# Windowed attention on eight cores: both banks of a PSUM pair read at once, one by ScalarE and one by VectorE

**Trace summary.** The page is one execution under the profiler, slowest core; times in us unless marked ns, Lnnn a source line. Parts: engine busy times, 40 slices in busy tenths (PEclk is TensorE's granted clock), DMA queues, the critical chain, the costliest instruction groups (busy, mean ns, idle before and its releaser), DMA issues.

```text
span 651.1 us, 33172 instructions; the slowest of 8 cores (644.8 to 651.1 us)
## 1 busy us (share of the span) xinstructions
PE 540.0 (83%) x14696; PEld 402.8 (62%) x14696; DVE 419.8 (64%) x812; ACT 391.8 (60%) x773; POOL 353.7 (54%) x366
## 2 busy tenths in 40 slices
PE   0038789999989999899989999988899689998875
PEld 0014566766766676576676677676576566775764
DVE  3754776766876676576676677677476465775650
ACT  0025487676667667567657767657467376666542
POOL 0000666656755756656665666666466456655761
PEclk9999999999999999999999999999899899999986
DMA  8962565655555556565563556555546455563530
GB/s 231 320 206 50 94 113 100 113 113 116 78 110 123 83 105 96 94 119 110 85 126 91 88 116 113 117 79 106 115 60 98 95 83 112 84 91 95 72 55 14
DMA packets 45903, 69.51 MB, mean 107 GB/s; under 512 B 6208, under 2 KB 43072, under 8 KB 45760
## 3 DMA queue, kind: packets, MB, share of 16 engines
q1 hardware_dynamic: 44064, 66.08, 54.0%
q10 hardware_dynamic: 1696, 1.31, 0.8%
HBM read 24.90 MB, written 4.72 MB: 45 GB/s over the span
## 4 chain that ended last, share of the span: by engine, by line
issue 49%; POOL 38%; DMA 5%; PE 4%; ACT 1%; DVE 1%; POOLq 1%; SPq 0%; ACTq 0%; DVEq 0%
POOL e_in L329 18%; POOL probs L347 12%; POOL e_half L339 8%; DMA k_sb<-x_ch 5%; PE ring L588 1%; ACT v_tok L394 1%; DVE stats L460 1%; PE ring L675 1%; PE ring L573 1%; PE ring L599 1%; POOLq L207 0%; SPq L285 0%; PE pt_ps L640 0%; PE ring L658 0%; ACT e_sb L412 0%
## 5 line engine op out<-in xcount | busy, mean ns | idle before, releaser
L329 POOL TENSOR_TENSOR e_in<-s_pos,row_max 128x512 f32<-128x512 f32 x144 | 154.2, 1092 | 105.4 <-DVE row_max L515 105.3
L599 PE MATMUL ring<-xn,w_qkv 64*64 64x192 f32 x3072 | 167.2, 333 | 21.9 <-ACT o_sb L432 10.2
L347 POOL TENSOR_TENSOR probs<-e_sb,row_inv 128x512 f32<-128x512 f32 x144 | 147.2, 1044 | 59.1 <-DVE row_inv L532 59.1
L599 PEld LDWEIGHTS ring<-xn,w_qkv 64*64 64x64 f32 x3072 | 102.2, 133 | 88.0 <-ACT o_sb L432 38.5
L496 DVE COPY k_sb<-ring 128x384 f32<-128x384 f32 x192 | 97.4, 548 | 87.8 <-PE ring L599 87.7
L412 ACT ACTIVATE e_sb<-e_in 128x512 f32<-128x512 f32 x144 | 90.7, 631 | 86.2 <-POOL e_in L329 86.1
L339 POOL TENSOR_TENSOR e_half<-e_sb 128x256 f32<-128x256 f32 x72 | 52.5, 730 | 119.0 <-ACT e_sb L412 119.0
L432 ACT ACTIVATE o_sb<-ring 128x512 f32<-128x512 f32 x144 | 78.2, 595 | 61.0 <-PE ring L658 60.3
L385 ACT ACTIVATE q_sb<-ring 128x384 f32<-128x384 f32 x192 | 84.0, 495 | 30.7 <-PE ring L599 30.3
L658 PE MATMUL ring<-pt_sb,v_sb 64*64 64x64 f32 x4608 | 88.2, 221 | 14.1 <-issue 10.1
L420 ACT ACTIVATE pt_sb<-pt_ps 128x512 f32<-128x512 f32 x144 | 85.2, 592 | 15.4 <-PE pt_ps L640 15.2
(11 more groups left out here) (32 smaller groups left out, 230.5 us busy)
## 6 DMA issues: line engine op xcount, KB each, us to landing
v_sb<-v_tok SPq DMA_DIRECT2D x384, 96.0 KB
k_sb<-x_ch SPq DMA_DIRECT2D x18, 512.0 KB, 9.0
x_in<-x_steps SPq DMA_DIRECT2D x48, 192.0 KB, 5.3
res<-x_out SPq DMA_DIRECT2D x24, 192.0 KB, 5.0
out<-y_sb SPq DMA_DIRECT2D x24, 192.0 KB, 4.1
w_qkv<-wkv ACTq DMA_DIRECT2D x2, 256.0 KB, 10.5
w_qkv<-wq ACTq DMA_DIRECT2D x2, 128.0 KB, 8.9
pos_raw<-pos ACTq DMA_DIRECT2D x2, 128.0 KB, 7.5
```

Source lines behind the costliest of these rows:

```text
L329: pool.tensor_tensor(e_in[:, w], s_pos[:, w], row_max[:, w, :, None].broadcast_to([P, HEADS, L]), ALU.subtract).then_inc(sub_made, 1)
L347: pool.tensor_tensor(probs[:, par, :, w, :], e_sb[:, par, w], row_inv[:, par, w, :, None].broadcast_to([P, HEADS, L]), ALU.mult).then_inc( ...
L599: last = mm(banks_of(use)[st][w * DH:(w + 1) * DH, i * SET_TOK:(i + 1) * SET_TOK], w_qkv[r, col:col + DH], xn[r, step % 2, w * SET_TOK:(w ...
```

**Timings so far.**

- median of 3 runs: 652.12 us (649.8 to 672.51)
- profiled execution: 652.86 us, span of its slowest core 651.1 us
- busy over the span: TensorE: 540.0 us, 83%
- VectorE: 419.8 us, 64%
- ScalarE: 391.8 us, 60%
- GpSimd: 353.7 us, 54%
- busy in the stretch from 200 to 500 us: TensorE: 273.64 us
- VectorE / ScalarE / GpSimd in that stretch: 204.45 / 202.22 / 183.67 us
- mean granted TensorE clock of that stretch: 0.99

**Computes.**

```python
def _L0_conv_ref(x, Wq, Wkv, Wo, bo, pos_emb):
    x = jnp.roll(x, shift=(-4, -4), axis=(1, 2))
    x_inp = x.reshape(nw, 64, 64)                 # nw windows, 64 tokens, 64 channels
    q = x_inp @ Wq
    k, v = jnp.split(x_inp @ Wkv, 2, axis=-1)
    ...                                           # to heads; q times DH ** -0.5
    sim = jnp.einsum('bhid,bhjd->bhij', q, k) + pos_emb
    attn = jax.nn.softmax(sim, axis=-1)
    out = jnp.einsum('bhij,bhjd->bhid', attn, v).reshape(nw, 64, 512)
    out = out @ Wo + bo
    ...
    return jnp.roll(out, shift=(4, 4), axis=(1, 2))
# _gn: group norm over 32 groups of 2 channels, over a whole image
return x + _L0_conv_ref(_gn(x), Wq, Wkv, Wo, bo, pos_emb)
```

**Change tried.** Before, one engine reads both banks of a pair: ScalarE for q, v and o, VectorE for k. After, ScalarE reads bank 0 and VectorE bank 1 of every pair of q, k, v and o, and a pair is free when both have counted. In VectorE's program the new read of o stands between the adding of the positions and the row maxima, and its first read of a part stands ahead of the adding of the positions. The output's read stays with VectorE alone and counts for two.

```diff
+READERS = 2
 def wait_banks(eng, use):
-    wait(eng, free_of(use), use_of[use] // PAIRS)
+    wait(eng, free_of(use), READERS * (use_of[use] // PAIRS))
 def wait_read(eng, use):
-    wait(eng, free_of(use), use_of[use] // PAIRS + 1)
+    wait(eng, free_of(use), READERS * (use_of[use] // PAIRS + 1))
+def part_place(use, st):
+    kind, step, n = use
+    bank = banks_of(use)[st]
+    if kind == "v":
+        return v_tok[:, step % 2, :, n, st, :], bank[:, :].rearrange("p (s d) -> p s d", d=DH)
+    return head_rows(q_sb if kind == "q" else k_sb, step, st, n), by_slice_of(bank)
+def o_place(slot, w):
+    ...
 # ScalarE: read_q and read_v become
+def read_part(use):
+    ...
+    wait_filled(act, use)
+    nc.scalar.activation(*part_place(use, 0), ACT.Copy).then_inc(free_of(use), 1)
 # ScalarE: read_o
-    for w in range(WIN):
-        last = nc.scalar.activation(...)
-    last.then_inc(free_of(use), 1)
+    nc.scalar.activation(*o_place(slot, 0), ACT.Copy).then_inc(free_of(use), 1)
 # VectorE: read_part, for k alone before
-    for st in range(SETS):
-        last = nc.vector.tensor_copy(head_rows(k_sb, step, st, n), by_slice_of(banks_of(use)[st]))
-    last.then_inc(free_of(use), 1)
+    wait_filled(dve, use)
+    nc.vector.tensor_copy(*part_place(use, 1)).then_inc(free_of(use), 1)
+def read_o(slot):
+    ...
+    wait_filled(dve, use)
+    nc.vector.tensor_copy(*o_place(slot, 1)).then_inc(free_of(use), 1)
 # VectorE, finish(step)
-    last.then_inc(free_of(use), 1)
+    last.then_inc(free_of(use), READERS)
 # VectorE, each turn
     sums(turn - 1, 0)
     sums(turn - 1, 1)
     inverses(turn - 1)
     read_part(part_ahead(turn, 0))
     add_positions(turn, 0)
     add_positions(turn, 1)
+    read_o(turn - BEHIND)
     read_part(part_ahead(turn, 1))
     maxima(turn, 0)
     maxima(turn, 1)
```

More of the change, by code:

```diff
@@ L247, in by_slice_of @@
             return bank[:, 0:2 * SET_TOK].rearrange("p (s u t) -> p s u t", s=2, t=UNIT_TOK)
+        def part_place(use, st):
[5 more added lines that the diff above has]
+        def o_place(slot, w):
+            step, tile = divmod(slot, TILES)
+            return (o_sb[:, step % 2, :, w, tile].rearrange("p s h t -> p h s t"),
+                    banks_of(("o", slot))[w][:, :].rearrange("p (h s t) -> p h s t", h=HEADS, s=SLICES))
         OUT_LOADS = SETS + WIN
@@ L377, in _ @@
             nc.scalar.activation(gn_v[:, :], gn_s[:, :], ACT.Exp)
-            def read_q(use):
-                _, step, n = use
-                if n == 0:
+            def read_part(use):
+                if use is None:
+                    return
+                kind, step, n = use
+                if kind == "v" and n == 0:
+                    wait_turned(act, step - 1)
+                if kind != "v" and n == 0:
                     wait(act, s_filled, TILES * (step - 1))
                 wait_filled(act, use)
-                for st in range(SETS):
-                    last = nc.scalar.activation(head_rows(q_sb, step, st, n), by_slice_of(banks_of(use)[st]), ACT.Copy)
-                last.then_inc(free_of(use), 1)
[L388 to L395, removed]
-                last.then_inc(free_of(use), 1)
[L398 to L402, removed]
+                nc.scalar.activation(*part_place(use, 0), ACT.Copy).then_inc(free_of(use), 1)
             for kind, n in PROJECTIONS:
@@ L430, in read_o @@
                     wait_filled(act, ("out", step - 2))
-                for w in range(WIN):
-                    last = nc.scalar.activation(o_sb[:, step % 2, :, w, tile].rearrange("p s h t -> p h s t"),
-                                                banks_of(use)[w][:, :].rearrange("p (h s t) -> p h s t", h=HEADS, s=SLICES),
-                                                ACT.Copy)
-                last.then_inc(free_of(use), 1)
+                nc.scalar.activation(*o_place(slot, 0), ACT.Copy).then_inc(free_of(use), 1)
             for turn in turns:
@@ L488, in read_part @@
             def read_part(use):
-                if use is None or use[0] != "k":
+                if use is None:
                     return
-                _, step, n = use
-                if n == 0:
+                kind, step, n = use
+                if kind == "v" and n == 0:
+                    wait_turned(dve, step - 1)
+                if kind != "v" and n == 0:
                     wait(dve, s_filled, TILES * (step - 1))
                 wait_filled(dve, use)
-                for st in range(SETS):
-                    last = nc.vector.tensor_copy(head_rows(k_sb, step, st, n), by_slice_of(banks_of(use)[st]))
-                last.then_inc(free_of(use), 1)
+                nc.vector.tensor_copy(*part_place(use, 1)).then_inc(free_of(use), 1)
+            def read_o(slot):
+                if not is_slot(slot):
+                    return
+                step, tile = divmod(slot, TILES)
+                use = ("o", slot)
+                wait_filled(dve, use)
+                if tile == 0 and step >= 2:
+                    wait_filled(dve, ("out", step - 2))
+                nc.vector.tensor_copy(*o_place(slot, 1)).then_inc(free_of(use), 1)
             for kind, n in PROJECTIONS:
```

**Forecast.** TensorE, busy for 91% of the steady part, bounded the kernel, with VectorE's softmax loop nearly as tight; 0.6 to 0.7 us more per turn, about 1.9 us per step, 24 times, gave 46 us: 696 us, range 668 to 722 us.

**After the run.** New time over old: 1.0798, so slower.

The kernel with the change takes 705.0 us (median; 701.44 to 712.86) against 652.76 us before: a ratio of 1.0798, with a 95% interval of 1.071 to 1.0887. It is slower by 52 us. (Every ratio here compares executions of the usual speed alone, each against runs of the kernel before made beside it, while a median in us can take in executions a few per cent longer; both kernels with stand-in instructions were profiled in such a longer one, so the lengths read from those two are upper bounds.)

A forecast was written before the change was run, and what follows sets the result against it.

The forecast's parts named there:

- Slower, near 696 us, in a range of 668 to 722 us: Whole kernel: predicted 696 us, with a chance of 0.88 for slower by over 2%.
- The sum: Whole kernel: 0.6 to 0.7 us more per turn, about 1.9 us per step, 24 times: 46 us.
- VectorE's added work of 4.0 us per step: VectorE, per step: 3 x 2 x 0.67 = 4.0 us of copies added to 16.4 us of busy time.
- Its waits for the half sums stay: VectorE's softmax loop: waits of about 3 us per step mostly stay, since they close the loop.
- The output product starts 1 us later: Output turn: VectorE reads o only after adding positions, ending at 314.5 instead of 313.4 us; the product starts 1 us later.
- In the other turns the parts that wait for o's pair come 1 us later too: TensorE, turns other than the output turn: parts waiting for o's pair also start 1 us later.
- The row maxima come 0.7 us later with q and k, about 1.5 us later with v: VectorE's row maxima, which GpSimd waits for: 0.7 us later in turns with q and k, about 1.5 us with v.
- 0.6 to 0.7 us more per turn, net of what ScalarE's lighter load gives back: Every turn: net lengthening of 0.6 to 0.7 us after ScalarE's lighter load, so about 1.9 us per step.
- The way to the other side, 635 us: VectorE's idle third takes the copies in, most TensorE waits for o and q halve: about 635 us; faster by over 2%: 0.04.
- The place of the copies matters more than the work they add: VectorE's program order: where the copies stand was said to matter more than their added 4.0 us per step.

The follow-up runs named there:

- both kernels with stand-in instructions: Against the change: row maxima of a constant table replace VectorE's copies of q, v, o, pair freed by ScalarE alone; in the loop 0.998, behind the row maxima 0.9911.

**Why the prediction was right, and which of its sizes were off.**

The main cause of the 52 us: after the change TensorE gets a pair of banks back only when VectorE's in-order program has come round to its half of the pair, and the same copies make that program longer, so it comes round late. For the loss as a whole both halves of that are needed. With VectorE's place and its count kept but only 2 columns copied, the kernel ran at 0.9894 of the time before. With row maxima of a constant table in place of the copies, about as long as they, but the pair freed by ScalarE alone, it ran at 0.998. With both it ran at 1.0798, and with neither at 0.9885. ScalarE's reads of k are in all four. The copies themselves are not slower for two engines reading one pair: on VectorE k's took 549 ns against 548 ns before, on ScalarE o's took 598 against 594 ns. (A step has three turns, told apart here by their parts: the q and k turn, the output turn and the v turn. A turn's length is read from one inverse of the row sums to the next, and lengths are medians of 20 turns where nothing else is said.)

- **Slower, near 696 us, in a range of 668 to 722 us.** Measured 705.0 us. The sum was 1.9 us per step; the trace has 2.26 us (26.52 against 24.26, mean steps). The sum doesn't quite give the forecast: 46 us on the 652.12 us then known are 698 us. It also lies near the measured time by some luck, as its terms erred both ways, as shown below.
- **VectorE's added work of 4.0 us per step, with 0.67 us for a copy of 512 columns.** Right: the copies of o took 0.681 us and of v 0.685 us. From 200 to 500 us VectorE was busy for 20.2 us per step after (228.46 us over 300 / 26.52 steps) and for 16.5 us before (204.45 us over 300 / 24.26 steps), 3.7 us more. The copy costs as much as the addition of positions, 0.679 us, which also has one operand in PSUM; the Trainium skill ("VectorE: DVE Perf Modes", section "Why PSUM operands drop a tier") says that a float32 operand in PSUM keeps VectorE at its base rate. The equal times fit that, but no run here has the same copy out of SBUF beside them.
- **Its waits for the half sums stay.** Right: 36.4 us in 300 us, 3.2 us per step, where it had been about 3.
- **The output product starts 1 us later, since VectorE reads o only after adding positions.** Right, and the cleanest part: 0.92 us later, and the turn 0.92 us longer (8.46 against 7.54 us, read from one output turn of each trace; the medians are 8.46 and 7.30 us). With o read ahead of the adding, the product started 1.17 us sooner, and the output turn's median fell from 8.46 to 7.62 us.
- **In the other turns the parts that wait for o's pair come 1 us later too.** Too much. In the q and k turn TensorE goes on 2.51 us after the inverse began, where it went on at 1.76 us: 0.75 us later. In the v turn it is 2.74 against 2.28 us (321.43 - 318.69 and 321.69 - 319.41): 0.46 us later. These are a q and k turn before, then one after:

```profile
304.56 0.25 DVE L532 RECIPROCAL row_inv<-row_sum 128x16 f32<-128x16 f32 x1
...
306.32 1.94 PE L599 MATMUL ring<-xn,w_qkv 64*64 64x192 f32 x32 [0.55 <-ACT o_sb L432]
306.80 1.27 DVE L515 TENSOR_REDUCE row_max<-s_pos 128x8 f32<-128x512 f32 x2
```

```profile
302.31 0.25 DVE L541 RECIPROCAL row_inv<-row_sum 128x16 f32<-128x16 f32 x1
...
304.82 1.53 PE L609 MATMUL ring<-xn,w_qkv 64*64 64x192 f32 x32 [0.91 <-DVE o_sb L506]
305.15 1.27 DVE L524 TENSOR_REDUCE row_max<-s_pos 128x8 f32<-128x512 f32 x2
```

- **The row maxima come 0.7 us later with q and k, about 1.5 us later with v.** In the q and k turn they start 2.84 us after the inverse began, where they started at 2.24 us, and that turn is 0.6 us longer (7.91 against 7.32). It is 7.90 us as well when row maxima of a constant table replace the copies and no pair waits for them, so there the length of VectorE's own loop decides. In the v turn, where three copies stand ahead of the maxima, these start 1.79 us later (3.20 against 1.41 us), but the turn is only 0.91 us longer.
- **What the prediction lacked is the v turn's real path.** It priced that turn by the maxima. The traces show another chain. TensorE can't project the last part of k until VectorE has read q, which stands behind the maxima; ScalarE now reads half of k too, ahead of its exponentials, and so the first exponential waits. Before, it waited as well, but for ScalarE's read of v, which needed nothing of VectorE. This is that stretch of the v turn before:

```profile
320.82 1.27 DVE L515 TENSOR_REDUCE row_max<-s_pos 128x8 f32<-128x512 f32 x2
...
323.90 1.09 ACT L394 ACTIVATE v_tok<-ring 128x512 f32<-128x512 f32 x2 [0.34 <-PE ring L588]
...
324.88 0.63 ACT L412 ACTIVATE e_sb<-e_in 128x512 f32<-128x512 f32 x1
```

  And with the change:

```profile
320.70 0.68 DVE L506 COPY o_sb<-ring 128x512 f32<-128x512 f32 x1
...
321.29 0.68 DVE L496 COPY v_tok<-ring 128x512 f32<-128x512 f32 x1
...
321.89 1.27 DVE L524 TENSOR_REDUCE row_max<-s_pos 128x8 f32<-128x512 f32 x2
...
322.65 2.04 POOL L344 TENSOR_TENSOR e_in<-s_pos,row_max 128x512 f32<-128x512 f32 x2 [1.58 <-DVE row_max L524]
323.07 0.55 DVE L496 COPY q_sb<-ring 128x384 f32<-128x384 f32 x1
...
323.68 0.88 PE L609 MATMUL ring<-xn,w_qkv 64*64 64x192 f32 x16 [0.31 <-DVE q_sb L496]
...
324.69 0.49 ACT L404 ACTIVATE k_sb<-ring 128x384 f32<-128x384 f32 x1 [0.67 <-PE ring L609]
...
325.07 0.62 ACT L414 ACTIVATE e_sb<-e_in 128x512 f32<-128x512 f32 x1
```

  The exponential starts at 325.07 us, though GpSimd had finished both halves of its input by 324.69 us. From the inverse it starts at 6.38 us (325.07 - 318.69), where it started at 5.47 us before (324.88 - 319.41): 0.91 us, the whole lengthening of the turn. With VectorE's load kept and the tie gone the v turn took 7.95 us, with the tie and no load 8.25 us, so here it takes both. That the exponential would also start sooner if ScalarE read k behind it wasn't tried, so ScalarE's part in this chain is read from the trace and not shown by a run.
- **The step that was mis-sized is "0.6 to 0.7 us more per turn, net of what ScalarE's lighter load gives back".** It measured 0.75 us (2.26 / 3). By turns, in medians, it was 0.59, 1.16 and 0.91 us with q and k, with the output and with v. The give-back is small: with VectorE's copies of q, v and o left out and the pair freed after ScalarE's one bank, the kernel gained 1.2% (an interval of 0.5 to 1.8%).
- **The way to the other side, 635 us, with VectorE's idle third taking the copies in.** That idle time is real, but the gain was sized too high. Even with VectorE's copies for nothing the ratio is 0.9885, in its runs 645.7 us. And the idle time did take in work as long as the copies when no pair depended on it (0.998). What it could not do is take them in on time.
- **The place of the copies matters more than the work they add.** Not as it was put. With every copy's place kept and only 2 columns copied nothing was lost (0.9894), so the place costs only with the work. Moving o's read ahead of the adding brought the ratio from 1.0798 to 1.0675, with intervals that overlap: a better place mended one turn of three. Giving o back to ScalarE altogether brought the mean step from 26.52 to 25.13 us.

**What to carry to other kernels.**

Before two engines share the freeing of a buffer, look up when the later of them reaches it in its own program order, and count the copies that the sharing adds to that program: the buffer is free at the later of the two times, not at half the sum. Idle time of an engine is no price list for this; an engine idle for a third of the time took in as much work nearly free of charge (0.998 of the time before) while nobody waited for it, and cost 8% once somebody did. First measure the ceiling with the second reader left out: here it was 1.2%, so little that no ordering of the copies was likely to pay.

**What the runs showed of the hardware that was not expected.**

Some turns are 1 us or more over the median of their kind, 8 of 60 in the kernel before and 6 of 60 after, and it isn't a matter of the ring: in each of them TensorE stands idle once for 0.7 to 4.4 us with nothing that the profile shows as its cause ("issue"). Two of these pauses in the kernel before, and then two in the kernel after:

```profile
465.72 0.45 PE L658 MATMUL ring<-pt_sb,v_sb 64*64 64x64 f32 x14 [1.87 <-issue]
...
509.87 0.28 PE L658 MATMUL ring<-pt_sb,v_sb 64*64 64x64 f32 x3 [4.39 <-issue]
```

```profile
503.07 0.46 PE L668 MATMUL ring<-pt_sb,v_sb 64*64 64x64 f32 x14 [1.55 <-issue]
...
548.51 0.28 PE L668 MATMUL ring<-pt_sb,v_sb 64*64 64x64 f32 x3 [3.05 <-issue]
```

In the kernel before, six of the eight turns begin at 263, 343, 422, 463, 505 and 551 us, in the kernel after all six at 237, 281, 413, 501, 545 and 592 us: distances that are multiples of about 40 and of about 44 us, which is five turns of either kernel (5 x 8.1 and 5 x 8.8 us). The other two before, at 454 and 582 us, don't fit. And where both kernels pause in the same turn of the program, which they do four times, they pause at the same instruction. The two pairs above are such: with 14 of the 64 products of probabilities and v left, and five turns later with 3 left. So the pause goes by the program and not by the time. TensorE has 2 x 14,696 instructions in 75 turns, 392 per turn and 1,960 in five. The Trainium skill ("Runtime: NRT & Kernel Launch", section "Instruction fetch mechanics") gives TensorE an instruction memory of 2,048 instructions, refilled in blocks while it runs, and calls the cost of a block's end mostly hidden. The distance is near that number; what TensorE waited for in those turns no run here shows. It doesn't explain the loss: all that the 60 turns are longer than their medians adds up to 24.9 us before and 16.8 us after. It does blur the small differences: with VectorE's copies of q, v and o left out and ScalarE alone freeing the pair, the medians of the three turns add up to 22.09 us and the mean step is 23.83 us, so part of what a shorter loop gains is not seen in the time.
